# Free stages in one planned order instead of paired turns, in a four-block hybrid kernel

**Profile.** How to read it: one execution, slowest core, us unless ns; L and a number is a source line. 1 busy time by engine, 2 the same in 40 slices (tenths; PEclk the granted TensorE clock), 3 DMA queues, 4 the chain that set the end, 5 groups by cost and what they waited for, 6 DMA issues and landing times.

```text
span 1120.1 us, 17319 instructions
## 1 busy us (share of the span) xinstructions
PE 676.2 (60%) x6778; PEld 524.2 (47%) x6778; DVE 453.1 (40%) x1487; ACT 276.0 (25%) x686; POOL 397.7 (36%) x387
## 2 busy tenths in 40 slices
PE   2463891649854494647791487365893647892272
PEld 1442781437542483336561277244662436562272
DVE  1536332475234631368214632258313367214311
ACT  0314250113231342013221424021322123221031
POOL 4100303189112303079504121349703079503302
PEclk9556595759896587658895669566997658796587
DMA  8100411041010131013000041003101013001141
GB/s 227 57 1 0 124 54 36 0 123 39 10 36 10 46 113 55 11 47 97 26 20 26 8 134 53 28 16 109 37 20 36 1 42 102 27 20 35 49 118 55
DMA packets 92402, 57.34 MB, mean 51 GB/s; under 512 B 8368, under 2 KB 89760, under 8 KB 92320
## 3 DMA queue, kind: packets, MB, share of 16 engines
q1 hardware_dynamic: 84064, 45.72, 14.0%
q0 software_dynamic: 4096, 8.40, 2.5%
q10 hardware_dynamic: 4160, 2.10, 0.7%
HBM read 37.39 MB, written 18.81 MB: 50 GB/s over the span
## 4 chain that ended last, share of the span: by engine, by line
PE 30%; POOL 30%; issue 18%; DVE 9%; ACT 6%; SPq 3%; DMA 3%; POOLq 1%; DVEq 0%; ACTq 0%
POOL scratch L614 10%; POOL scratch L611 6%; PE bank L917 5%; POOL xs L570 5%; PE bank L928 4%; POOL slot_rows L563 3%; PE bank L1089 3%; ACT h L677 2%; PE bank L974 2%; POOL ssr L596 2%; POOL ssr L545 2%; PE bank L1115 1%; DMA slot_outs<-os 1%; PE bank L858 1%; PE bank L1098 1%
## 5 line engine op out<-in xcount | busy, mean ns | idle before, releaser
L570 POOL DMA_INDIRECT xs<-slot_outs,slot x64 | 62.3, 974 | 272.4 <-DMA slot_outs<-os 255.3
L677 ACT ACTIVATE h<-bank,b1c 128x128 f32<-128x128 f32 x256 | 73.2, 369 | 203.5 <-PE bank L917 203.4
L614 POOL TENSOR_TENSOR scratch<-scratch 128x512 f32<-128x512 f32 x88 | 116.5, 1323 | 7.3
L917 PE MATMUL bank<-xsT,W 128*128 128x128 f32 x512 | 89.9, 317 | 26.0 <-DVE xsT L1334 19.7
L563 POOL DMA_INDIRECT slot_rows<-xn_moe,slot x64 | 64.3, 1004 | 88.2 <-DVE slot L1296 70.4
L917 PEld LDWEIGHTS bank<-xsT,W 128*128 128x128 f32 x512 | 74.6, 218 | 39.1 <-DVE xsT L1334 22.9
L1028 PE MATMUL bank<-WC,xT 128*128 128x384 f32 x128 | 62.1, 645 | 43.0 <-issue 22.0
L928 PE MATMUL bank<-W,h 128*128 128x128 f32 x512 | 83.8, 304 | 0.0
L928 PEld LDWEIGHTS bank<-W,h 128*128 128x128 f32 x512 | 70.9, 208 | 8.8 <-issue 5.4
L611 POOL TENSOR_SCALAR scratch<-vT,firl 128x512 f32<-128x512 f32 x80 | 65.0, 812 | 0.0
L545 POOL TENSOR_TENSOR ssr<-ss,mhalf 128x8 f32<-128x8 f32 (+1 forms) x8 | 18.4, 2305 | 129.3 <-DVE ss L1234 129.2
(11 more groups left out here) (280 smaller groups left out, 1366.3 us busy)
## 6 DMA issues: line engine op xcount, KB each, us to landing
WD<-in_L_ffn_W SPq DMA_DIRECT2D x112, 128.0 KB, 2.2
xs<-slot_rows SPq DMA_DIRECT2D x40, 256.0 KB, 3.0
slot_outs<-os SPq DMA_DIRECT2D x40, 256.0 KB, 2.3
W<-in_L_ffn_W ACTq DMA_DIRECT2D x4, 512.0 KB, 10.4
W<-in_L_ffn_W SPq DMA_DIRECT2D x1, 2048.0 KB, 9.1
xs<-slot_rows SPq DMA_DIRECT2D x8, 192.0 KB, 2.4
slot_outs<-os SPq DMA_DIRECT2D x8, 192.0 KB, 2.1
slot_rows<-zeros SPq DMA_DIRECT2D x1, 1472.0 KB, 12.8
```

Source lines behind the costliest of these rows:

```text
L570: pool.indirect_dma_start(got[:, i, :], None, os_dram[:, :], bass.IndirectOffsetOnAxis(slot[:, i:i + 1], 0)).then_inc(d_got, 16)
L614: pool.tensor_tensor(dst, dst, tap[:, k % 2, :], ALU.add).then_inc(pstep, 1)
L677: ins = act.activation(h[:, i // 2 % 2, i % 2, m, :], tile(FH[1], i % 2 * HH + m), ACT.Gelu, bias=b1t[:, m:m + 1])
L917: mm = pe.matmul(tile(FH[1], t % 2 * HH + m), W1t[:, m * P:(m + 1) * P], xsT[:, t // TG % 2, t % TG, :], start=True, stop=True)
```

**Old kernel.**

| what | value |
|---|---|
| time, median of 3 runs (lowest to highest) | 1122.97 us (1120.52 to 1123.37) |
| the profiled execution: its time, its span | 1121.84 us, 1120.1 us |
| TensorE busy | 676.2 us (60%) |
| VectorE busy | 453.1 us (40%) |
| GpSimd busy | 397.7 us (36%) |
| ScalarE busy | 276.0 us (25%) |
| mean granted TensorE clock | 0.736 of full speed |
| chain that ended last, by engine | PE 30%, POOL 30%, issue 18%, DVE 9%, ACT 6%, queues and DMA 7% |

**Reference program.**

```python
x = x + gated(layernorm(x))     # q, k, v, decay; recurrence S = S * exp(g) + k v^T ; o = q S ; gate, rms, Wo
x = x + experts(layernorm(x)) + layernorm(x)   # 16 experts, top 2: router, gelu(x W1 + b1) W2 + b2, weighted
x = x + delta(layernorm(x))     # 4-tap convolutions, delta rule in chunks of 32, two FIR filters (3 and 31 taps),
                                # mixed by a small gelu network, rms, Wo
x = x + experts(layernorm(x)) + layernorm(x)
```

**Patch.** The barriers, the clearing of semaphores and the hardware loop over blocks go. Every semaphore now counts on through the whole program: `at(s, k, v)` is the value v of the k-th pass. The generators are called stages (`fold`, `gated`, `route`, `expert`, `delta`); a layer norm is now the first step of its own stage, and the experts' pass is split into `route` and `expert`. One table gives each stage's start and each step's offset; every engine emits the steps of all stages sorted by that number:

```diff
-        GLA_PACE = [2, 1, 2, 1, 1, 3, 7, 6, 6, 6, 6, 6, 6, 6]
-        DELTA_PACE = ([2, 1, 1, 0, 2]
...
-        def all_turns(eng, moe, gla, delta, norm, fold):
-
-            turn(None, None, [], norm(0))
-            turn_over(eng, 0)
-            turn(fold(), gla(0, True), FOLD_PACE, norm(1), steps=FOLD_STEPS)
-            turn_over(eng, 1)
-            turn(moe(0), gla(1), GLA_PACE, norm(0, True), late=True)
-            turn_over(eng, 0)
-            with eng.Fori(0, NB - 2) as i:
-                turn(moe(i + 1), delta(i), DELTA_PACE, norm(i + 2))
-                turn_over(eng, 1)
-                turn(moe(i), gla(i + 2), GLA_PACE, norm(i + 1))
-                turn_over(eng, 0)
-            turn(moe(NB - 1), delta(NB - 2), DELTA_PACE, norm(NB - 1, True), late=True)
...
+        MOES = [("gated", 0), ("gated", 1), ("gated", 2), ("delta", 0), ("gated", 3), ("delta", 1), ("delta", 2), ("delta", 3)]
+        SCAN_FIRST = 19
         FIR_AT = 8
+        FIR_US = 2.05
+
+        X_STEPS = GROUPS + PAIRS + TILES
+        D_AT = ([0, 3, 6, 9, 12, 15, 18, 20, 24, 31, 34, 37, 40, 43, 46, 49, 52, 56, 62]
+                + [66 + 1.375 * i for i in range(2 * NC)]
+                + [112, 114, 116, 119, 121, 125, 131, 136, 139])
+        STEP_AT = {
+            "fold": [0, 3, 6, 9, 12, 15],
+            "gated": [0, 3, 6, 9, 11, 12, 23, 26, 29, 34, 36, 40, 43, 47, 49, 55, 58],
+            "route": [0, 3, 5, 7, 10, 14, 17],
+            "expert": [-4] + [1.0 * i for i in range(X_STEPS)] + [X_STEPS + 1, X_STEPS + 4, X_STEPS + 15],
+            "delta": D_AT,
+        }
+        STARTS = {
+            "fold": [4],
+            "gated": [0, 62, 200, 345],
+            "route": [62.5, 124.5, 262.5, 298, 408, 441, 583, 726],
+            "expert": [96, 160, 300, 362, 446, 508, 617, 760],
+            "delta": [154, 297, 440, 583],
+        }
+
+
+        order = []
+        for name, begins in STARTS.items():
+            for k, start in enumerate(begins):
+                for i, off in enumerate(STEP_AT[name]):
+                    order.append((start + off, name, k, i))
+        order.sort()
+
+        def in_order(**stages):
+
+            running = {}
+            for _, name, k, i in order:
+                if i == 0:
+                    running[name, k] = stages[name](k)
+                next(running[name, k])
```

The PSUM banks and the scratch area are divided anew, so that a gated mixer, a pass of the experts and a delta mixer can be under way together. The experts had three banks and now have two, the mixers shared four and now have two and three:

```diff
-        FH, FY = bank[0:2], bank[2]
-        M0, M1, M2, M3 = M = bank[3:7]
-        STATE = bank[7]
+        F0, F1, G0, G1_, D0, D1, D2, STATE = bank
```

```diff
+                for i in range(8, SCAN_FIRST + 2 * NC):
+                    end = sum(D_AT[8] + FIR_US * j < D_AT[i + 1] for j in range(len(taps)))
+                    filter(begin, end)
```

More of the change, by code:

```diff
@@ new lines, in block @@
+        def block(t):
+            return t[:, :].rearrange("p (t d) -> p t d", d=P)
+        gn = Norm("gla")
+        xTg = sb("xTg", [P, N])
+        A1, A2, A3, qs, A5, A6, A7, A8, A9 = (sb(f"gla{i}", [P, N]) for i in range(1, 10))
+        z = zl = ks = A1
+        ez = lnf = Ei = qi = A2
+        thq = H = A3
+        DT = Et = ki = A5
+        g1T = A5[0:AD, :]
+        D8 = E8q = q8 = A6
+        E8k = k8 = A7
+        D16 = E16 = qk16 = A8
+        D32 = E32 = qk32 = A9
+        og, osq, oT = block(A6), block(A7), A8
@@ L266, in hybrid_kernel @@
[L266 to L271, removed]
+        dn = Norm("delta")
+        xT = sb("xT", [P, HALO + N])
+        vT = sb("vT", [P, VHALO + N])
+        vB, kn = sb("vB", [P, NT, P]), sb("kn", [P, NT, P])
+        qT = sb("qT", [P, N])
+        beta = sb("beta", [P, NT, BH])
+        BOFF = sb("BOFF", [P, NG, CH])
@@ new lines, in hybrid_kernel @@
+        dl, dT = block(part(R3, 0)), part(R3, 1)
+        kb, qn = (block(part(R4, i)) for i in range(2))
+        us = groups(R4[:, :], 2 * BD)
+        hid = R4[:, :].rearrange("p (m n) -> p m n", n=N)
+        knT, kbT = (part(R5, i) for i in range(2))
+        U, Wt = (block(part(R5, i)) for i in range(2))
+        flT = Wt
+        VK = R6[:, :].rearrange("p (t h c) -> p t h c", h=BH, c=2 * BD)
+        wT, ua = part(R6, 0), block(part(R6, 1))
+        X32 = groups(R7[:, :], CH)
+        fsT = block(R7)
@@ L326, in expert_weights, with expert_order @@
-        def expert_weights(t):
+        def expert_order():
+            for p in range(PAIRS + 1):
+                if p == 0:
+                    yield "turn", 0
+                if p < PAIRS:
+                    yield "up", p
+                if p % 2 == 0 and p // 2 + 1 < GROUPS:
+                    yield "turn", p // 2 + 1
+                if p:
+                    for t in (2 * p - 2, 2 * p - 1):
+                        if t < TILES:
+                            yield "down", t
+        MOES = [("gated", 0), ("gated", 1), ("gated", 2), ("delta", 0), ("gated", 3), ("delta", 1), ("delta", 2), ("delta", 3)]
@@ L332, in turn @@
-        def turn(moe, mixer, pace, norm, late=False, steps=MOE_STEPS):
-            left = steps if moe else 0
-            def moe_steps(count):
-                nonlocal left
-                for _ in range(min(count, left)):
-                    next(moe)
-                    left -= 1
-            moe_steps(1 if steps == MOE_STEPS else 0)
-            for count in pace:
-                next(mixer)
-                moe_steps(count)
-            if late:
-                moe_steps(left)
-            for _ in range(2 if norm else 0):
-                next(norm)
-                moe_steps(1)
-            moe_steps(left)
-            for rest in (moe, mixer, norm):
-                assert rest is None or next(rest, True), "steps left over"
@@ L387, in hybrid_kernel, with tiles_of, nothing, stage @@
-        block = ctx.enter_context(nc.Block())
-        @block.sync
+            return WD1[:, t - E, :], WD2[:, t - E, :, :], b1d[:, m % 2, t - E, :]
+        def tiles_of(g):
+            return min(TG, TILES - TG * g)
+        def nothing(name):
+            def stage(k):
+                for _ in STEP_AT[name]:
+                    yield
+            return stage
+        block_ = ctx.enter_context(nc.Block())
+        @block_.sync
         def _(sp):
@@ new lines, in load, with expert @@
+            def load(m, g):
+                n = tiles_of(g)
+                sp.dma_start(xs[:, g % 2, 0:n, :],
+                             xs_dram[m % 2][TG * g * P:(TG * g + n) * P, :].rearrange("(t p) d -> p t d", p=P)
+                             ).then_inc(d_xs[g % 2], 16)
+            def expert(m):
+                sp.wait_ge(d_rows, at(d_rows, m, 32 * NT))
+                if m:
+                    sp.wait_ge(e_sT, at(e_sT, m - 1, GROUPS))
+                load(m, 0)
+                load(m, 1)
+                sp.wait_ge(f_ej, at(f_ej, m, 1))
+                if m:
+                    sp.wait_ge(e_dn, at(e_dn, m - 1, TILES))
+                else:
+                    sp.wait_ge(s_turned, TAPS + 1)
@@ L461, in experts @@
                                  w2[bass.ds(e, 1), :, :].rearrange("e (m p) n -> p (e m) n", p=P)).then_inc(d_wts, 16)
-                for g in range(2, GROUPS):
-                    sp.wait_ge(f_sT, g - 1)
-                    load(g)
-                    if g >= 4:
-                        keep(g - 4)
-                for g in range(GROUPS - 4, GROUPS):
-                    keep(g)
-            for parity in (0, 1):
-                clear(parity)
-            experts()
-            clear(0)
-            with sp.Fori(0, NB - 2) as i:
-                experts()
-                clear(1)
-                experts()
-                store(i)
-                clear(0)
-            experts()
-            clear(1)
-            experts()
-            store(NB - 2)
-            clear(0)
-            experts()
-            store(NB - 1)
+                yield
+                for kind, t in expert_order():
+                    if kind == "turn" and t + 2 < GROUPS:
+                        sp.wait_ge(e_sT, at(e_sT, m, t + 1))
+                        load(m, t + 2)
+                    if kind == "down" and (t % TG == TG - 1 or t == TILES - 1):
+                        g, n = t // TG, t % TG + 1
+                        sp.wait_ge(e_os, at(e_os, m, g + 1))
+                        sp.dma_start(os_dram[m % 2][TG * g * P:(TG * g + n) * P, :].rearrange("(t p) d -> p t d", p=P),
+                                     os[:, g % 2, 0:n, :]).then_inc(d_os[g % 2], 16)
+                    yield
+                yield
+                yield
+                layer, b = MOES[m]
+                if layer == "delta":
+                    sp.wait_ge(moe_done, at(moe_done, m, 1))
+                    sp.dma_start(out_dram[:, b * NT:(b + 1) * NT, :], X[:, b * NT:(b + 1) * NT, :]).then_inc(stored, 16)
+                yield
+            in_order(fold=nothing("fold"), gated=nothing("gated"), route=nothing("route"), expert=expert, delta=nothing("delta"))
             sp.wait_ge(stored, 16 * NB)
         N_SMALL = 10 + HH + 1 + BH + 1
-        @block.gpsimd
+        @block_.gpsimd
```

(149 more changed lines are left out.)

1285 lines of the change are left out of this document (593 added, 692 removed).

**Estimate beforehand.** The prediction took the order to bound the kernel: four delta turns in a row, no engine full. Start 178, four passes 612 and last experts 88 sum to 878, say 880 us, between 840 and 945.

**After the run.** New time over old: 1.0124, so slower.

The changed kernel took 1144.45 us (median of 20 runs, 1127.72 to 1149.52) against 1122.79 us (20 runs, 1120.24 to 1127.84). The ratio is 1.0124, with a 95% interval of 1.0100 to 1.0148: slower by 1.2%. Ratios compare only the runs within 1.5% of their kernel's fastest (10 of the 20 after, all 20 before), which is why the two medians of all runs lie further apart, by 1.9%.

A forecast was written before the change was run, and what follows sets the result against it.

The forecast's parts named there:

- The two turns of 108 us: Between delta turns, gated mixer 2 or 3 ran beside a delta layer's experts; predicted to leave the path, saving 216 us.
- goes into the holes of the delta stretches: Work of gated mixers 2 and 3, with routing and experts, was to fit by busy time inside delta mixers one and two.
- 153 us for each pass: Estimated length of each delta pass, with the turn-over gone and a layer norm of about 10 us added; 612 for four.
- the turn-over: Change from one turn to the next, 7.1 us of it issue, predicted to go from the delta pass.
- I take 178: Start of the first delta pass, predicted at 178 us instead of 188, the first experts no longer tied to gated mixer 1.
- The last stretch: The last experts, after the final delta pass, predicted to keep their 88 us.
- The way to the other side: Early-placed steps hold up the delta scan: 216 us return, plus 48 for shared PSUM banks, 1144 us; slower's chance 0.04.
- 48 for the banks: In the slower case, 12 us more on each of four delta passes for PSUM banks that are now shared.

**Why the prediction was wrong.**

**What the time went into.** The main cause is that stages merged into a delta pass (the stretch from a delta mixer's layer norm to its residual add) lengthen it by most of their own time: moved out again between the passes, gated mixers 2 and 3 cost 179 us, and 136 of these come back when they run inside. The two turns of 108 us in which gated mixers 2 and 3 ran are off the path, and the four delta passes grew from 158, 155, 155 and 160 us to 225, 243, 198 and 170, which gives 208 of the 216 us back. With parts left out of the changed kernel, the growth falls into three:

| what | us | read from |
|---|---|---|
| a pass with one expert pass in it and no gated mixer, on each of four | 52 | 170 where the turns of before, with one expert pass too, took 155 to 160 |
| a gated mixer inside passes 0 and 1 | 55 + 34 | 225.8 and 242.8 us with it, 170.9 and 208.4 without (49 and 55 with the experts left out) |
| a second expert pass inside passes 1 and 2 | 38 + 29 | 208 and 199 where one expert pass makes 170 |

**The step that failed: the work of the two turns "goes into the holes of the delta stretches".** The prediction put this work at nothing, since TensorE was busy for only 102 of the 155 us of a delta turn and a turn of 108 held 61. It cost 156 us, the last two rows of the table. The average hid two kinds of stretches. In the scan, the chain of 16 chunks that carries the delta mixer's state along the rows, TensorE was not idle: in pass 0 it was busy for 33.6 of 39 us with the gated mixer left out. When only TensorE's instructions of the mixer were put back, without a wait for any other engine, the scan took 64 us, of which 60.3 were busy, and the pass 24 us more. That is work in series, and it is nearly half of what the gated mixer costs in that pass (55 us). Before the scan there are holes, but each is a wait of a chain through three or four engines, and a step can only use it if it stands in the right place of each of their queues. There the changed kernel took 22 us more than with the mixer's steps on the other engines left out. In one instance ScalarE had a finished result of the delta mixer to copy at 300.9 us and did a gated mixer's exponentials until 314.4, because they stand first in its queue, while TensorE waited for 13.4 us. TensorE was idle for 58 us in a pass with only a routing beside it, and for 76 in the pass that was meant to be filled.

A part of the price is the clock. In the scan of pass 0 the granted clock was 0.50 to 0.59 of full with the mixer's products or without, and its products with the state took 421 ns; in the delta turns of before, which ran experts in the scan, it was 0.86 to 0.93 and they took 297 ns. How much of the 52 and the 55 us is due to that was not isolated.

**"153 us for each pass".** This sum started from the turns of 155 us, which held one expert pass each. The changed kernel's pass of the same content takes 170 us, 17 more than forecast, 68 on four. With only a routing in it, it takes 142. The prediction also took 7.1 us of "issue" at 605 us for the turn-over; in these 7 us the trace of before has the delta mixer's last products, its residual add (L1226) and the start of the next layer norm (L1205), so this row doesn't price the barrier. It also placed the work of the two turns into the first and second delta pass, expert passes included; the expert passes ran in the second and third, two in each of these.

```profile
607.91 2.07 PE L1151 MATMUL bank<-bWo,oT 128*128 128x128 f32 x8 [0.78 <-ACT oT L820]
610.21 0.69 DVE L1226 TENSOR_TENSOR X<-X,bank 128x512 f32 x1 [2.02 <-PE bank L1151]
610.81 0.86 DVE L1205 BATCH_NORM_STATS2 st_mixer<-X 128x6 f32 x4
```

**"I take 178" for the begin of the first delta pass.** It began at 206 us, 18 us later than before and 28 later than forecast. The first expert pass, which stands ahead of it, took 52 us from first to last product in place of 43; the rest wasn't isolated. The last stretch was right: 90 us for 88. With these terms the forecast of 878 us becomes the measured span: 878 + 68 + 156 + 28 + 2 = 1132 us.

**The way to the other side was named and given too little weight.** The prediction wrote of steps that hold up the scan behind them and of shared PSUM banks, with 1144 us as the price, and gave slower 4%. The mechanism is the right one. That its 1144 us is the measured 1144.45 is luck: it had 216 us for the two turns and 48 for the banks on top of 880, and the runs show 156 us for the merged work, 68 on the passes and 28 at the start, and a profiled execution of 1134 us. One shared bank has a price of its own. With a bank for the turned rows of the last four expert passes, in place of the one that they share with the experts' first product, the kernel took 1111.9 us, ratio to the kernel before 0.9892 (0.9835 to 0.9949), so that bank is worth 2.3%, about 26 us. With the shared bank the rows can be turned only when ScalarE has emptied it of the experts' first product, for which TensorE waits 42.0 us over the whole kernel, and 18.6 with the other bank; the last expert pass, alone on the core, takes 42.7 us from first to last product with it and 37.4 without. This alone decides whether the change is a loss or a small gain, but it touches neither 225 nor 243.

**Was the overlap worth anything?** Yes, a little. With gated mixers 2 and 3 moved out again between the delta passes, and all else as changed, the kernel took 1179.9 us, ratio 1.0508 for 1.0124. The overlap brings 3.8%, 43 us (35 by the medians of all runs), out of the 179 us that the two mixers then cost on the path. The rest of the change (free stages, fewer banks for each, other splits, the layer norm inside the pass), with that plan, costs 5% by itself. Which of its parts, beside the bank, makes up those 57 us was not tried.

**Is it the place in the plan?** Not in the way of a single number. Starting the two gated mixers 22 and 24 units earlier took the exponentials away from the copy that the scan waits for, and the kernel took 1148.1 us, ratio 1.0206: pass 0 fell by 8 us and pass 1 rose by 18. In pass 0 the scan became 26 us shorter, since the mixer's products now ran ahead of it, but VectorE then stood at a gated step and did others before the delta mixer's elimination, which began 81 us into the pass for 63. Whether a plan with real durations in place of its units (the table has 139 for a delta pass and 143 from one to the next) would do much better is open.

**What to carry to other kernels.**

Before work is moved into the idle time of a busy chain, read that idle time stretch by stretch: a scan that keeps TensorE busy for 86% of its time (33.6 of 39 us) takes in next to nothing, however low the average of the pass is. In queues that run strictly in order, a merged step can cost its own time plus the wait for its own inputs, on every engine that it uses; measure the pass bare, and with each part added, before a plan is built on sums of busy time. And when concurrency is bought with PSUM banks, price the bank first: here one shared bank was worth 2.3%, more than the whole loss of 1.2%.

**What the runs showed of the hardware.**

The granted clock doesn't follow the busy time alone. In the scan of pass 0 with only TensorE's part of the gated mixer, TensorE was busy for 60.3 of 64 us by the profile, and the granted clock was 0.50 of full, the lower of its two levels. In a part of the scan of pass 1 of the kernel with gated mixers 2 and 3 left out, with an expert pass beside it, it was busy for 48.0 of 52 us at 0.96:

```profile
488.00:540.00 52.00, 48.02 (x399) 38.29 (x398) 12.39 (x36) 16.66 (x51) 4.32 (x5) 0.96 0.15 43
```

The same scan products take 421 ns each in pass 0 of the changed kernel, whose scan has a granted clock of 0.51, and 297 ns in the scan of the second delta turn before, which had experts in it and 0.89. The instructions of line L1115 in that scan, then of its counterpart L1098 before (duration ns as least, median, most; first and last start):

```profile
L1115 PE MATMUL bank<-Sbd,R x30: 273/421/423, 323.7 to 390.9; 128*32 128x128 f32 x30
```

```profile
L1098 PE MATMUL bank<-Sbd,scratch x30: 272/297/423, 531.0 to 575.6; 128*32 128x128 f32 x30
```

Over all runs, scans with experts' products for nearly all of their length had a granted clock of 0.85 to 0.96, but for one at 0.79 (pass 1 with the gated mixers started earlier), and scans without any had 0.51 to 0.63, with the gated mixer's products or without. The Trainium skill says on "TensorE: Matmul & The Clock Gate" (What's actually happening) that the clock is set by how busy TensorE has been recently. By the profile's busy time alone these rows don't bear that out: 94% busy stood at 0.50, and 92% at 0.96. What else counts was not isolated here.

The time of the changed kernel varies more from run to run, by 1.9% for 0.7% before, and mostly with the clock: its quickest run (1127.72 us) had a mean granted clock of 0.734, its slowest (1149.52 us) 0.712. One run of the twenty does not fit, with 0.741, the highest of all, at 1146.32 us.
